# A three-layer transformer kernel: norm and router in one stage, an awaited store moved to its reader, projection weights loaded a stage early

## The edit

The norm ahead of each router (`feature_norm`) and the router become one stage, `norm_router`. The router's products are issued chunk by chunk behind the norm's scalings, the high parts of the tokens are copied by chunk, and the low parts are cut by VectorE at the end of the stage in place of GpSimd. GpSimd's cuts of expert weights start with the joined stage; in `g1` all 27 are made in the attention (24 there and 3 in the router before). The stage no longer awaits its store: the experts' SyncE does, ahead of the first load of a share. The shared expert's share is neither stored nor loaded, and its hidden values are not multiplied. The window blocks' projection weights and tables get a place that lives for the whole kernel, shared with the narrow attention's `probs`, and are loaded in the stage before: by `f2`'s norm and by the encoder's `b1f`.

```diff
 class Tokens:
...
-    def __init__(self, phase, width):
+    def __init__(self, phase, width, E):
         self.width = width
         self.high, self.low = phase.sb("h_high", [128, width], F32R), phase.sb("h_low", [128, width], F32R)
+        self.combine_T = phase.sb("combine_T", [E, width])
+        self.stored = phase.sem("combine_stored")
...
-def router(nc, tag, sbuf, h, tokens, split, gate, bias, combine_dram, E, K, softmax_first, cuts):
...
+def norm_router(nc, tag, sbuf, src, h, tokens, split, gate, bias, combine_dram, E, K, softmax_first, cuts,
+                center=True, weight=None, early=None):
...
+    per_chunk = max(1, width // (4 * 128))
+    C = per_chunk * 128
+    nch = width // C
...
+        first = [p.ps(f"first{s}") for s in range(2)]
+        power = [p.ps(f"power{s}", [128, per_chunk]) for s in range(2)]
+        spread = [p.ps(f"spread{s}", [128, C]) for s in range(2)]
         logits = p.ps("logits", [128, NT, E])
-        turned = [p.ps(f"turned{n}") for n in range(len(groups))]
         idle = p.ps("idle", [128, 128])
...
-        combine_T, ones = p.sb("combine_T", [E, width]), p.sb("ones", [1, width])
...
+        held = h if center else src
...
-            for t in range(NT):
-                mm = pe.matmul(logits[:, t, :], h[:, chunk(t, 128)], gate[:, 0:E], start=True, stop=True)
-            mm.then_inc(logits_done, 1)
...
+            def centre(n):
+                if n >= 2:
+                    pe.wait_ge(kept, n - 1)
+                pe.matmul(first[n % 2][:, 0:C], sbuf["centre_w"][:], src[:, chunk(n, C)], start=True,
+                          stop=True).then_inc(centre_done, 1)
+            def powers(n):
+                pe.wait_ge(squared, n + 1)
+                if n >= 2:
+                    pe.wait_ge(dev_done, n - 1)
+                for t in range(per_chunk):
+                    mm = pe.matmul(power[n % 2][:, t:t + 1], square[:, chunk(n * per_chunk + t, 128)],
+                                   sbuf["mean_w"][:, 0:1], start=True, stop=True)
+                mm.then_inc(power_done, 1)
+            def widen(n):
+                pe.wait_ge(inv_done, n + 1)
+                if n >= 2:
+                    pe.wait_ge(scaled, n - 1)
+                for t in range(per_chunk):
+                    column = inv[:, n * per_chunk + t:n * per_chunk + t + 1]
+                    mm = pe.matmul(spread[n % 2][:, chunk(t, 128)], column.to_broadcast([128, 128]),
+                                   sbuf["ident"][:], start=True, stop=True, skip_group_check=True)
+                mm.then_inc(spread_done, 1)
+            def route(n):
+                pe.wait_ge(scaled, n + 1)
+                for t in range(n * per_chunk, (n + 1) * per_chunk):
+                    mm = pe.matmul(logits[:, t, :], h[:, chunk(t, 128)], gate[:, 0:E], start=True, stop=True,
+                                   skip_group_check=True)
+                mm.then_inc(logits_done, 1)
+            if center:
+                centre(0)
+                centre(1)
+                keep_busy(4)
+            else:
+                keep_busy(9)
+            for n in range(nch):
+                powers(n)
+                if center and n + 2 < nch:
+                    centre(n + 2)
+                if n >= 1:
+                    widen(n - 1)
+                if n >= 2:
+                    route(n - 2)
+            widen(nch - 1)
+            route(nch - 2)
+            keep_busy(2)
+            route(nch - 1)
...
-                    mm = pe.transpose(turned[n][0:E, chunk(t % 4, 128)], combine[:, t, :], sbuf["ident"][:])
+                    mm = pe.transpose(first[n][0:E, chunk(t % 4, 128)], combine[:, t, :], sbuf["ident"][:])
...
-            for piece in pieces:
-                act.activation(tokens.high[:, piece], h[:, piece], ACT.Copy).then_inc(high_done, 1)
+            def squares(n):
+                if center:
+                    act.wait_ge(centre_done, n + 1)
+                act.activation(square[:, chunk(n, C)], first[n % 2][:, 0:C] if center else src[:, chunk(n, C)],
+                               ACT.Square).then_inc(squared, 1)
+            def deviations(n):
+                act.wait_ge(power_done, n + 1)
+                act.activation(dev[:, chunk(n, per_chunk)], power[n % 2][:], ACT.Sqrt, bias=sbuf["eps"][:, 0:1]
+                               ).then_inc(dev_done, 1)
+            squares(0)
+            squares(1)
+            for n in range(nch):
+                deviations(n)
+                if n + 2 < nch:
+                    squares(n + 2)
+            prime(act, sbuf, ACT.Exp)
+            for n in range(nch):
+                act.wait_ge(scaled, n + 1)
+                act.activation(tokens.high[:, chunk(n, C)], h[:, chunk(n, C)], ACT.Copy).then_inc(high_done, 1)
             act.wait_ge(shifted, 1)
...
-                act.activation(combine_T[:, at], turned[n][0:E, 0:128 * len(group)], ACT.Copy).then_inc(copied, 1)
+                act.activation(tokens.combine_T[:, at], first[n][0:E, 0:128 * len(group)], ACT.Copy
+                               ).then_inc(copied, 1)
...
+        def lows(dve):
+            dve.wait_ge(scaled, nch)
+            dve.wait_ge(high_done, nch)
+            for piece in pieces:
+                dve.tensor_tensor(tokens.low[:, piece], h[:, piece], tokens.high[:, piece],
+                                  ALU.subtract).then_inc(low_done, 1)
+            dve.wait_ge(low_done, len(pieces))
         @block.vector
         def _(dve):
+            def keep(n):
+                if center and n < nch:
+                    dve.wait_ge(squared, n + 1)
+                    dve.tensor_copy(h[:, chunk(n, C)], first[n % 2][:, 0:C]).then_inc(kept, 1)
+            def inverse(n):
+                dve.wait_ge(dev_done, n + 1)
+                dve.reciprocal(inv[:, chunk(n, per_chunk)], dev[:, chunk(n, per_chunk)]).then_inc(inv_done, 1)
+            def scale(n):
+                at = chunk(n, C)
+                if center:
+                    dve.wait_ge(kept, n + 1)
+                dve.wait_ge(spread_done, n + 1)
+                if weight is None:
+                    dve.tensor_tensor(h[:, at], held[:, at], spread[n % 2][:], ALU.mult).then_inc(scaled, 1)
+                else:
+                    dve.scalar_tensor_tensor(out=h[:, at], in0=held[:, at], scalar=weight,
+                                             in1=spread[n % 2][:], op0=ALU.mult, op1=ALU.mult
+                                             ).then_inc(scaled, 1)
+            keep(0)
+            keep(1)
+            for n in range(nch + 1):
+                if n < nch:
+                    inverse(n)
+                keep(n + 2)
+                if n >= 1:
+                    scale(n - 1)
...
-            dve.wait_ge(logits_done, 1)
+            dve.wait_ge(logits_done, nch)
...
+            lows(dve)
         @block.gpsimd
         def _(pool):
-            if softmax_first:
-                pool.memset(ones[:], 1.0).then_inc(ones_set, 1)
-                pool.wait_ge(ones_set, 1)
-            for n, piece in enumerate(pieces):
-                pool.wait_ge(high_done, n + 1)
-                pool.tensor_tensor(tokens.low[:, piece], h[:, piece], tokens.high[:, piece],
-                                   ALU.subtract).then_inc(low_done, 1)
             split.cut(pool, cuts)
-            pool.wait_ge(low_done, len(pieces))
         @block.sync
         def _(sp):
-            if softmax_first:
-                sp.wait_ge(ones_set, 1)
-                sp.dma_start(combine_dram[E:E + 1, 0:width], ones[:]).then_inc(stored, 16)
+            if early is not None:
+                early.load(sp)
             split.load(sp, cuts)
             sp.wait_ge(copied, len(groups))
-            sp.dma_start(combine_dram[0:E, 0:width], combine_T[:]).then_inc(stored, 16)
+            sp.dma_start(combine_dram[0:E, 0:width], tokens.combine_T[:]).then_inc(tokens.stored, 16)
             split.load(sp, cuts + split.STAGES)
-            sp.wait_ge(stored, 32 if softmax_first else 16)
-def experts(nc, tag, sbuf, tokens, split, x, combine_dram, total, pool_lows, inner=None):
+def experts(nc, tag, sbuf, tokens, split, x, combine_dram, total, pool_lows, inner=None, shared=False):
...
+    SCALED = (total - 1 if shared else total) * per_expert
...
+            sp.wait_ge(tokens.stored, 16)
             for k in range(total):
-                if k >= SHARES:
-                    sp.wait_ge(hidden_done, (k - SHARES + 1) * per_expert)
-                sp.dma_start(share[k % SHARES][:], combine_dram[k:k + 1, 0:width].to_broadcast([128, width])
-                             ).then_inc(share_loaded[k % SHARES], 16)
+                if k * per_expert < SCALED:
+                    if k >= SHARES:
+                        sp.wait_ge(hidden_done, (k - SHARES + 1) * per_expert)
+                    sp.dma_start(share[k % SHARES][:], combine_dram[k:k + 1, 0:width].to_broadcast([128, width])
```

(90 more changed lines are left out.)

## What the kernel has to compute

```python
x = x + 0.5 * moe(layernorm(x), L0)          # 8 experts, top 2 by softmax, and a shared expert
x = x + causal_attention(layernorm(x))       # 16 heads of 8
x = x + 0.5 * moe(layernorm(x), L0)
x = x + 0.5 * window_layer(layernorm(x))     # L1_ffn: below
x = x + encoder_layer(layernorm(x))          # bidirectional inside 128 tokens, two norms
x = x + 0.5 * window_layer(layernorm(x))

def moe(xt):
    scores = softmax(xt @ gate_w.T)
    _, indices = top_k(scores + gate_bias, 2)
    combine = (one_hot(indices, 8) * take_along_axis(scores, indices)[..., None]).sum(axis=1)
    y = sum(mlp(xt, w1[e], w2[e], w3[e]) * combine[:, e:e + 1] for e in range(8))
    return y + mlp(xt, sw1, sw2, sw3)        # mlp: silu(x @ w1.T) * (x @ w3.T) @ w2.T

def window_layer(x):                         # 16 heads, 4 key heads, window 128
    x = x + window_attention(rmsnorm(x) @ qkv_w + qkv_b) @ proj_w + proj_b
    h2 = rmsnorm(x)
    topv, topi = top_k(h2 @ gate_w + gate_b, 4)         # of 32 experts
    combine = zeros.at[tokens, topi].add(softmax(topv))
    return x + sum(combine[:, e] * (silu(g) * u @ W_down[e]) for e in range(32))
```

## Baseline

| what | value |
|---|---|
| median of 3 runs | 782.23 us |
| the profiled execution, its time and the span of its slowest core | 784.16 us, 782.5 us |
| PE, DVE, ACT, POOL busy | 669.7, 500.5, 366.4, 200.5 us |
| norm and router of f1, and its experts | 8.0 to 35.9, to 88.0 us |
| norm and router of f2, and its experts | 280.5 to 296.2, to 341.0 us |
| norm, projection and attention of g1 | 342.0 to 427.0 us |
| norm and router of g1, and its experts | 434.0 to 451.0, to 520.0 us |
| norm and router of g2 (experts follow) | 726.0 to 737.5 us |

### Profiler output for the unedited kernel

How to read it: one execution, slowest core, us unless ns; L and a number is a source line. 1 busy time by engine, 2 the same in 40 slices (tenths; PEclk the granted TensorE clock), 3 DMA queues, 4 the chain that set the end, 5 groups by cost and what they waited for, 6 DMA issues and landing times. The chain is left out here.

```text
span 782.5 us, 11334 instructions; the slowest of 8 cores (769.9 to 782.5 us)
## 1 busy us (share of the span) xinstructions
PE 669.7 (86%) x3661; PEld 432.0 (55%) x3661; DVE 500.5 (64%) x1085; ACT 366.4 (47%) x781; POOL 200.5 (26%) x237
## 2 busy tenths in 40 slices
PE   8899998389998988968798789967999997788798
PEld 6767775133333366857344678842244337644697
DVE  1389995498884135856894468846978123674376
ACT  2245553203555524551687245540056752377355
POOL 0445532000111101308980245401000000600033
PEclk9999999688999989998899899997999998999999
DMA  4142200601100002142440154349310001300143
GB/s 107 39 159 94 75 0 18 153 2 46 48 1 2 0 1 82 42 152 58 131 122 1 27 167 117 92 124 97 70 53 1 1 20 39 115 28 0 38 108 82
DMA packets 53026, 49.18 MB, mean 63 GB/s; under 512 B 27711, under 2 KB 44671, under 8 KB 52583
## 3 DMA queue, kind: packets, MB, share of 16 engines
q1 hardware_dynamic: 44543, 46.38, 21.3%
q10 hardware_dynamic: 8424, 2.07, 1.5%
HBM read 43.82 MB, written 3.04 MB: 60 GB/s over the span
## 5 line engine op out<-in xcount | busy, mean ns | idle before, releaser
L1963 ACT ACTIVATE a1x_probs<-a1x_e_bank 128x1024 f32<-128x1024 f32 (+3 forms) x64 | 52.1, 865 | 72.6 <-PE a1x_e_bank L1838 72.0
L1927 DVE TENSOR_REDUCE a1x_maxima<-a1x_bank 128x1 f32<-128x512 f32 (+3 forms) x128 | 68.6, 585 | 21.8 <-PE a1x_bank L1766 14.8
L1963 ACT ACTIVATE b1x_probs<-b1x_e_bank 128x1024 f32<-128x1024 f32 x48 | 46.4, 1022 | 64.3 <-PE b1x_e_bank L1838 64.2
L1927 DVE TENSOR_REDUCE b1x_maxima<-b1x_bank 128x1 f32<-128x512 f32 x96 | 60.0, 684 | 12.5 <-PE b1x_bank L1766 12.2
L1766 PE MATMUL a1x_bank<-a1a_k_slot,a1a_q_slot 72*128 72x512 bf16 (+3 forms) x128 | 44.6, 371 | 1.8 <-DVE a1x_maxima L1927 1.4
L1726 POOL TENSOR_SCALAR_AFFINE_SELECT a1x_probs<-a1x_probs 128x256 f32<-128x256 f32 x32 | 12.9, 406 | 106.6 <-ACT a1x_probs L1963 106.1
L676 ACT ACTIVATE f1e_high<-f1e_hidden 128x512 fp32r<-128x512 f32 x36 | 22.8, 632 | 34.2 <-DVE f1e_hidden L697 34.1
L1766 PE MATMUL b1x_bank<-b1a_k_slot,b1a_q_slot 72*128 72x512 bf16 x96 | 37.2, 401 | 0.0
L780 POOL TENSOR_TENSOR g2w_qkv_low<-g2w_win_qkv_w,g2w_qkv_high 128x256 fp32r<-128x256 f32 x8 | 5.7, 728 | 122.5 <-ACT g2w_qkv_high L831 122.5
L1838 PE MATMUL a1x_e_bank<-a1a_q_slot,a1a_k_slot 75*128 75x512 bf16 (+3 forms) x128 | 32.0, 340 | 2.1 <-ACT a1x_probs L1963 1.8
L161 POOL TENSOR_TENSOR g_w_low<-g_w_raw,g_w_high 128x384 fp32r<-128x384 f32 x32 | 32.4, 1013 | 2.6
(11 more groups left out here) (538 smaller groups left out, 1851.6 us busy)
## 6 DMA issues: line engine op xcount, KB each, us to landing
g_w_raw<-in_win_experts SPq DMA_DIRECT2D x32, 192.0 KB, 2.4
g1e_share<-scratch_combine SPq DMA_DIRECT2D x32, 192.0 KB, 3.1
f1e_share<-scratch_combine SPq DMA_DIRECT2D x9, 512.0 KB, 4.2
g2e_share<-scratch_combine SPq DMA_DIRECT2D x32, 128.0 KB, 3.0
f_w_raw<-in_moe_w SPq DMA_DIRECT2D x9, 384.0 KB, 3.6
a1a_k_slot<-scratch_causal_k_parts SPq DMA_DIRECT2D x12, 192.0 KB
f2e_share<-scratch_combine SPq DMA_DIRECT2D x9, 256.0 KB, 4.1
b1x_window<-scratch_bias_table SPq DMA_DIRECT2D x6, 320.0 KB, 3.9
```

Of the source, the lines that this page charges most:

```text
L1927: dve.tensor_reduce(maxima[:, k0 // NC, col:col + 1], from_bank[:, 0:width], AX, ALU.max).then_inc(taken, 1)
L1963: act.activation(probs[u % 2][:, 2 * pair:2 * pair + 2, 0:width], e_bank[pair][:, :, 0:width], ACT.Exp, scale=scale).then_inc(exp_done, 1)
```

## Forecast, written ahead of the run

No engine was taken as saturated at the four joints; one serial chain from the norm's last scaling to the shares' load ends each. Terms 2.4 + 1.5 + 1.3 + 0.9 + 1.4 + 1.4 + 1.0 + 0.8 + 1.8 = 12.5 us gave 769.7, range 763.5 to 778.

## Timing with the edit

New time over old: 0.9839, so faster.

The changed kernel takes 772.38 us, the median of 8 runs, beside 785.09 us for the kernel before on the same chips (8 runs): a ratio of 0.9839 (95% interval 0.9803 to 0.9874), 12.7 us less. The forecast was 769.7 us, range 763.5 to 778, counted from the 782.23 us of three runs.

A forecast was written before the change was run, and what follows sets the result against it.

The forecast's parts named there:

- Routed chunk by chunk, the logits come 2.4 us earlier in the first mixture: First mixture's joint: router products issued behind each scaling, not after the whole norm, bring the logits 2.4 us earlier.
- 1.3 us in the second mixture, 0.9 in the last window block: Joints of second mixture (half the tokens, three small copies before its exponential) and last window block (a quarter): 1.3 and 0.9 us gained.
- The boundary and the earlier routing give 1.4 us in the first window block: First window block's joint: router products taking 1.39 us, with the stage boundary ahead of them, counted as 1.4 us gained.
- A cut beside an addition costs 1.5 us in the first mixture, and 2.4 in the window block: Routers: moving GpSimd's cuts from beside VectorE's operations gains 1.5 us (into first mixture's norm) and 2.4 (into window block's attention).
- 1.0 us comes back as contention in the attention: First window block's attention: contention from the three cuts moved there gives back 1.0 of the 2.4 us.
- Weights a stage early end a wait of 1.0 us: Weights over 256 keys, loaded a stage early: ScalarE's 1.01 us wait for a table ends, counted as 1.0 us.
- 0.8 us for the store no longer awaited, 0.2 a joint: Four joints: the store's wait moves, but the share's load still follows it, so only 0.2 us each, 0.8 in all.
- 1.8 us for the unscaled shared expert: Mixtures' closing chains: a 0.69 us multiply removed from the second, four of 0.84 from the first, partly hidden: 1.8 us.
- The way to a slower kernel: Woven routing products lengthen norms, moved cuts and early loads slow attention and second mixture: ending near 785 us; no separate chance.

## Review

### Why the prediction was right, and which of its steps were not

The kernel went from 785.09 to 772.38 us; 769.7 was forecast, and the sum of 12.5 us met 12.7 measured. Several steps under it were mis-sized, one was right for a reason that was not the stated one, and their errors cancelled: that the sum met the result is in part luck.

**The main cause.** Call a joint the stretch from a norm's first squaring, through the router, to the experts' first product. The four joints together became 9.95 us shorter (64.40 to 54.45 us, medians over the cores added up). Two things did it, and neither is the whole. One is GpSimd's work, taken from beside the router's serial chain on VectorE: from the logits to the combine weights that chain took 6.35 us and then 3.85 in the first window block, and 6.45 and then 5.20 in the first mixture. With GpSimd's work away alone, in two stages as before, the joints shrink by 4.0 us; put back into the changed kernel it costs 6.9 us (4.1 in the first window block, 2.05 and 0.75 in the mixtures). The other is the stage boundary between norm and router, with what it did to TensorE: from the kernel with GpSimd's work away (60.40 us of joints) to the changed one is 5.95 us. Outside the joints the unscaled shared expert gives 2.85 us (with it scaled again the two mixtures' experts took 1.65 and 1.2 us longer from their first scaled product), and the weights loaded a stage early give 1.1 (late again, the stretch before the first projection grew from 8.10 to 9.20 us). Together 9.95 + 2.85 + 1.1 = 13.9 us, 1.2 more than the whole gained. These are medians of cores in one execution each, and the whole is set by the slowest core; where the 1.2 us went was not followed up.

- *Routed chunk by chunk, the logits come 2.4 us earlier in the first mixture.* Sized a little too high, and the reason was wrong. They came 1.85 us earlier (11.00 to 9.15 us after the norm's first squaring) with the products woven in, and 2.35 us earlier (8.65) with all of them issued after the last scaling. The gain is the missing boundary; the weave costs, as it holds TensorE's filler products back until they stand ahead of the last routing. With the weave undone the kernel took 771.06 us, a ratio of 0.9811 beside 0.9839.
- *1.3 us in the second mixture, 0.9 in the last window block.* Measured 1.85 and 0.45; unwoven, these joints are 2.7 and 0.85 us shorter than before. The second mixture's 1.85 holds a part that was not counted: in the kernel before, the transposes of the combine weights waited 1.0 to 1.1 us behind filler products on five of eight cores, and in the changed kernel 0.35 in the median.
- *The boundary and the earlier routing give 1.4 us in the first window block.* Right: the logits came 1.5 us earlier.
- *A cut beside an addition costs 1.5 us in the first mixture, and 2.4 in the window block.* Right: 1.45 and 2.6, with GpSimd's work away alone.
- *1.0 us comes back as contention in the attention.* Right in size, though before and after hide it (83.65 and 83.55 us from the projection to the next norm). With 24 cuts in that stretch and not 27, and the stretch otherwise as in the changed kernel, it took 82.60 us. The attention itself, from its first score product to the first product of the output projection, took 57.5 to 58.2 us on the eight cores with 24 cuts and 58.5 to 60.6 with 27, and VectorE was busy in it for 52.0 to 53.8 us and 54.1 to 55.5. So something else gave the same back; what it was is not shown. (The earlier weights may have a part in it: with them late the stretch took 84.05 us, but its cores scatter from 83 to 85.)
- *Weights a stage early end a wait of 1.0 us.* Right, 1.1.
- *0.8 us for the store no longer awaited, 0.2 a joint.* Not shown. The share's load follows the store in either form, as the prediction itself says. With the store awaited at the stage's end again the kernel took 770.13 us (ratio 0.9804). The first scaled product then came 0.35, 0.3 and 0.1 us later behind the store in the second mixture and the two window blocks, and 1.2 us sooner in the first mixture (7.35 for 8.55), less than its cores differ among themselves.
- *1.8 us for the unscaled shared expert.* Right in mechanism, too small: 2.85. Each experts' stage ends in a chain of product, multiply, high part, low part and down products; on one core, from last product to the sum it took 4.32 us with the multiply and 3.14 without, 1.18 us apart and not the 0.69 that was counted: the product ended at 318.45 us and the multiply began at 318.96, behind a low part on VectorE.

The way to a slower kernel, that the woven products and moved cuts lengthen norms and attention, exists, but is small: the weave costs 0.4 to 0.7 us a joint in three of them, and the moved cuts 1 us in the attention.

Three times, in the whole kernel, lie closer than their intervals: 0.9839 for the changed kernel, 0.9811 unwoven and 0.9804 awaited do not show that either variant is faster. What is said of single parts rests on the stretches.

### What to carry to other kernels

Where a stage is one serial chain of small VectorE operations, look first at what GpSimd does beside it: work of 1 us there turned additions of 0.25 us into 1.07, and moved into the attention it cost 1.0 us where its absence gave 2.6. Before weaving work into a pipeline, ask what stands behind it in that engine's queue; here the merged stage paid and the weave inside it did not. Time from the store of a small result to its use is a chain of its own, and moving the wait for it along the chain gained 0.35 us at most in any joint here and nothing that shows in the whole. And measure with one part undone, not only before and after: from the kernel before to the changed one the attention took the same, and only the kernel with the cuts put back showed what the move cost.

### What the runs showed of the hardware

**VectorE waits for GpSimd to the end of GpSimd's instruction.** A multiply-compare of 0.26 us took 1.04 when it started 0.07 us after GpSimd's 0.99 us subtraction, while a reduction beside a cast of GpSimd's took its usual 0.17. The Trainium skill, page "SBUF — State Buffer", section "Who interferes with whom", says that a VectorE instruction with two SBUF inputs contends with a GpSimd instruction that reads SBUF, and that one with a single input, outside the two-port modes, doesn't. The trace agrees: on all eight cores of the kernel before and of the one with GpSimd's work put back, VectorE's reductions, reciprocals and searches for the largest values kept their length beside GpSimd's subtractions (0.22, 0.20 and 0.15 us in the first mixture) while an addition with two SBUF inputs took up to 1.85 us there. A VectorE cast was stretched too, with its single input: in the first mixture it takes 0.20 us alone, and with GpSimd's work put back

```profile
24.19 1.81 POOL L161 TENSOR_TENSOR f_w_low<-f_w_raw,f_w_high 128x768 fp32r<-128x768 f32 x1
25.24 0.81 DVE L618 CAST f1r_placef<-f1r_place 128x64 f32<-128x64 uint32 x1
```

it ends with GpSimd's subtraction (26.05 and 26.00 us).

**TensorE's clock fell where norm and router were two stages.** I had not expected it. These are the timings of the router's filler products in the first window block on core 5 (min, median and longest in ns), of the kernel before and then of the changed one:

```profile
L443 PE MATMUL g1r_idle<-ident,mean_w x40: 275/421/582, 441.8 to 450.0; 128*128 128x128 f32 x40
```

```profile
L449 PE MATMUL g1r_idle<-ident,mean_w x62: 275/275/377, 412.9 to 424.5; 128*128 128x128 f32 x62
```

At 2.4 GHz such a product takes 275 ns, at 1.2 GHz 421. The first number is the cores of eight whose granted clock fell to 0.5 between the start of the router (0.7 us ahead of its first product) and the experts; the second those whose filler products had a median of 421 ns, which tells that it stayed low for most of them (f1 and f2 are the mixtures, g1 the window block):

| fell, and median of 421 ns | f1 | f2 | g1 |
|---|---|---|---|
| before | 7 (one core not recorded), 6 | 8, 5 | 8, 4 |
| before, GpSimd's work away | 8, 4 | 8, 6 | 8, 2 |
| after | 0, 0 | 6, 0 | 1, 0 |
| after, unwoven | 3, 0 | 1, 0 | 2, 0 |
| after, GpSimd's work put back | 7 (one core not recorded, its fillers at 419 ns), 0 | 7, 0 | 7, 0 |

In the second mixture and the window block all cores of the two-stage kernels came out of the norm at 1.00. TensorE had finished the norm's last products and stood idle at the stage's end, 1.07 us before the router's first product; in the joined stage that pause is gone. The Trainium skill, page "TensorE: Matmul & The Clock Gate", section "HAM oscillation — how this bites in real kernels", tells of waits between groups of products that throttle TensorE to half rate again. The granted clock of 1.00 and then 0.52 agrees with it in kind. It does not show that this pause alone does it: the last row of the table has one stage and no such pause, and with VectorE's chain stretched the clock fell all the same, only later (in the window block 7 to 10 us behind the router's first product, and at most 2.3 in the kernel before). In the first mixture, at the kernel's start, some cores were at 1.2 GHz in the norm already, in the changed kernel too; the one that stayed there for most of the joint took 23.2 us for it, the others 16.9 to 18.5.

Since the fillers stand ahead of the transposes in TensorE's queue, a low clock holds the transposes up. In the kernel before that made 14.9 to 15.2 us of the second mixture's joint on five cores, and 13.5 to 13.9 on the three where the clock rose sooner; with GpSimd's work away it made 15.2 to 15.4 us of the window block's joint for 14.0 to 14.1. In the kernel before, whose chain in the window block was longer, the transposes did not wait there (under 0.1 us). No run held the clock fixed, so its share of the 5.95 us stays open.

**The landing of a share scatters.** In the first mixture the first scaled product came 7.25, 7.25 and 7.35 us after the store in the three kernels whose stage awaits it, and 7.75 to 8.55 us in the five that don't. In the second mixture it is not so: 6.6, 6.3 and 6.2 us in the three, 5.2 to 6.6 in the five. The cores of one kernel differ by 1 to 3 us. The cause was not tried.
